# Two attention layers on eight cores: the remainder of the maximum by single columns, and the inverse sums in a PSUM bank

**Profile.** One profiled execution on the slowest core, in us unless ns is written; L12 is line 12 of the kernel. 1 busy time (PEld: TensorE's weight loads), 2 busy tenths in 40 slices (PEclk: granted clock), 3 DMA queues, 4 the chain that ended last, 5 costly groups with the idle time before them and its releaser, 6 DMA issues.

```text
span 931.5 us, 15432 instructions; the slowest of 8 cores (929.0 to 931.5 us)
## 1 busy us (share of the span) xinstructions
PE 851.0 (91%) x6068; PEld 380.3 (41%) x6068; DVE 667.0 (72%) x1089; ACT 526.3 (57%) x888; POOL 570.5 (61%) x351
## 2 busy tenths in 40 slices
PE   5899899899989998989989989989999999999997
PEld 2444366343333333324654435644333333332364
DVE  8788456797888788745676965578887878784533
ACT  6366632366666566565646664325666666666633
POOL 8422333389999999983311224335999999999500
PEclk8699999799999999999999999997999999999999
DMA  4000000000000000000100000000000000000001
GB/s 108 0 1 1 1 23 0 1 1 2 2 1 1 14 1 1 1 1 12 23 12 12 1 1 0 1 1 1 1 2 1 1 1 2 1 1 2 1 12 34
DMA packets 3527, 6.63 MB, mean 7 GB/s; under 512 B 1280, under 2 KB 1536, under 8 KB 3456
## 3 DMA queue, kind: packets, MB, share of 16 engines
q1 hardware_dynamic: 3232, 5.61, 2.5%
q10 hardware_dynamic: 224, 0.04, 0.0%
HBM read 3.56 MB, written 2.10 MB: 6 GB/s over the span
## 4 chain that ended last, share of the span: by engine, by line
PE 50%; POOL 21%; DVE 16%; ACT 7%; issue 5%; DMA 0%; POOLq 0%; ACTq 0%; DVEq 0%
PE work L648 24%; POOL duos L597 15%; PE acc L648 15%; PE ring L648 10%; ACT probs L1219 5%; DVE mx L1443 4%; DVE mx L1496 4%; POOL quads L600 3%; DVE mx_cols L1457 2%; POOL qall L600 2%; DVE pooled L1475 1%; DVE inv L1514 1%; PE acc L975 1%; DVE y_pad L1549 1%; DVE keys L1701 1%
## 5 line engine op out<-in xcount | busy, mean ns | idle before, releaser
L1219 ACT ACTIVATE probs<-work 128x512 f32<-128x512 f32 x512 | 276.4, 598 | 174.6 <-PE work L648 88.0
L597 POOL TENSOR_TENSOR duos<-probs 128x1024 f32<-128x1024 f32 x120 | 282.9, 2357 | 56.3 <-ACT probs L1219 34.0
L1443 DVE TENSOR_REDUCE mx<-ring 128x1 f32<-128x512 f32 x360 | 236.3, 682 | 82.2 <-PE ring L648 81.6
L648 PE MATMUL acc<-probs,pt_ct 64*64 64x512 f32 x2048 | 288.6, 607 | 5.0 <-ACT probs L1219 0.6
L648 PE MATMUL work<-x_in,keys 64*64 64x512 bf16 x1024 | 172.7, 390 | 23.1 <-ACT probs L1219 21.4
L648 PE MATMUL ring<-keys,x_in 64*64 64x512 bf16 (+1 forms) x656 | 131.3, 400 | 6.3 <-DVE mx L1443 3.1
L1443 DVE TENSOR_REDUCE mx<-work 128x1 f32<-128x512 f32 x152 | 103.5, 681 | 21.9 <-PE work L648 21.7
L648 PEld LDWEIGHTS work<-x_in,keys 64*64 64x64 bf16 x1024 | 55.5, 107 | 150.8 <-ACT probs L1219 79.8
L648 PEld LDWEIGHTS acc<-probs,pt_ct 64*64 64x64 f32 x2048 | 78.6, 133 | 47.5 <-ACT probs L1219 35.1
L623 POOL TENSOR_TENSOR x_in<-part,coarse 64x512 bf16<-64x512 f32 x32 | 43.9, 1371 | 75.2 <-ACT coarse L1133 74.3
L1496 DVE TENSOR_REDUCE mx<-ring 128x1 f32<-128x512 f32 x116 | 76.2, 686 | 19.2 <-PE ring L648 18.4
(11 more groups left out here) (173 smaller groups left out, 1027.5 us busy)
## 6 DMA issues: line engine op xcount, KB each, us to landing
x_in<-in_x SPq DMA_DIRECT2D x8, 256.0 KB, 4.0
out<-quads SPq DMA_DIRECT2D x16, 128.0 KB, 2.4
pc<-in_w_c SPq DMA_DIRECT2D x1, 576.0 KB, 5.1
pc<-in_w_c2p SPq DMA_DIRECT2D x1, 288.0 KB, 5.6
pc<-in_w_c2c SPq DMA_DIRECT2D x1, 288.0 KB, 6.4
idn<-in_ident SPq DMA_DIRECT2D x1, 64.0 KB, 5.5
wi<-in_w_in ACTq DMA_DIRECT2D x1, 32.0 KB, 3.9
proj_v<-in_w_v SPq DMA_DIRECT2D x2, 16.0 KB, 3.7
```

What stands on the lines that cost most here:

```text
L597: nc.gpsimd.tensor_tensor(duos[:, :, :], *halves, ALU.add).then_inc(duo_ready, 1)
L648: return nc.tensor.matmul(o, a, r, start=start, stop=stop)
L1219: nc.scalar.activation(probs[:, t % 8, :], score_bank(c, t), ACT.Exp).then_inc(exp_done, 1)
L1443: v.tensor_reduce(mx[:, par, lt, kc:kc + 1], bank, AX.X, ALU.max).then_inc(max_done, 1)
```

**Old kernel.**

| | us |
|---|---|
| median of 3 runs | 933.15 (933.02 to 988.15) |
| profiled execution | 933.29 |
| its span (slowest core) | 931.5 |
| TensorE matmul busy | 851.0 (91%) |
| VectorE busy | 667.0 (72%) |
| GpSimd busy | 570.5 (61%) |
| ScalarE busy | 526.3 (57%) |
| chain that ended last | TensorE 50%, GpSimd 21%, VectorE 16%, ScalarE 7%, issue 5% |

**Reference program.**

```python
# layer 0
theta = einsum('oc,bchw->bohw', w_theta, x).reshape(b, c8, s)
phi = maxpool2(einsum('oc,bchw->bohw', w_phi, x)).reshape(b, c8, s4)
g = maxpool2(einsum('oc,bchw->bohw', w_g, x)).reshape(b, c2, s4)
beta = softmax(einsum('bcs,bct->bst', theta, phi), axis=-1)
o = einsum('bct,bst->bcs', g, beta).reshape(b, c2, h, w)
x = gamma * einsum('oc,bchw->bohw', w_o, o) + x
# layer 1
p = bn_relu(conv3x3(x, w_pam1), ...)
energy = einsum('nlo,nom->nlm', wq p + bq, wk p + bk)
p = gamma_pa * einsum('ncm,nlm->ncl', wv p + bv, softmax(energy, axis=-1)) + p
c = bn_relu(conv3x3(x, w_cam1), ...)
energy = einsum('ncl,ndl->ncd', c, c)
c = gamma_ca * einsum('ncd,ndl->ncl', softmax(max(energy) - energy), c) + c
feat = bn_relu(conv3x3(p, w_pam2), ...) + bn_relu(conv3x3(c, w_cam2), ...)
out = einsum('oc,nchw->nohw', w_out, feat) + b_out
```

**Modification.** It has three parts. The remainder in `finish_max` is formed by four operations on single columns, each with a column as its scalar operand, in place of one subtraction of two four-column tensors; the sign is turned by a multiplication with -1. The inverse sums of layer 1 are spread by the transpose into the PSUM bank of the sums and not into an SBUF tile, so the product has one operand in PSUM, and the bank comes free for TensorE when the product is done (`u_ready`) and not when the sums are inverted (`total_taken`). The order strings have the fold `T` and the mix `m` at other places: the fold one tile later, the mix one tile earlier, with VectorE's and ScalarE's tokens to match, and the plan holds the sums' bank for 8 uses and not 7.

```diff
-PE_STEP1 = ("P1 x x p x x x w x w x x w x S x w A x x w T x x w x x w x x w x x w m x x w x x w x x w x x w x x w "
+PE_STEP1 = ("P1 x x p x x x w x w x x w x S x w A x x w x T x w x x w x x w x x w x m x w x x w x x w x x w x x w "
              "r x x w")
-ACT_STEP1 = "e k e e e e e e e e e e e e e e e e e e e e e y e e e e e e e e r e e"
-DVE_STEP1 = "u u k u u u u u u u u n0 u c u u u n1 u n2 u u n3 u u u u u u u z u y u u f u u u u u"
+ACT_STEP1 = "e k e e e e e e e e e e e e e e e e e e e e y e e e e e e e e e r e e"
+DVE_STEP1 = "u u k u u u u u u u u n0 u c u u n1 u n2 u n3 u u u u u u u u u z y u u u f u u u u u"
...
-HELD = {'mix': 6, 'sum': 7, 'attn': 2, 'row': 5}
+HELD = {'mix': 6, 'sum': 8, 'attn': 2, 'row': 5}
...
-        inv = sb("inv", [P, CHUNK])
+        inv = sb("inv", [C, CHUNK])
...
                 if kind == "sum":
-                    pe.wait_ge(total_taken, b * NCH + c + 1)
+                    pe.wait_ge(u_ready, step_no(b, 1, c) + 1 + 1)
...
                 dve.wait_ge(mx_step, at + 2)
-                v.tensor_tensor(left, mx1[:, par, :], whole if layer else whole.bitcast(F32),
-                                ALU.subtract).then_inc(mx_ready, 1)
+                for lt in range(QT):
+                    tile = whole[:, lt:lt + 1]
+                    last = v.tensor_scalar(left[:, lt:lt + 1], tile if layer else tile.bitcast(F32),
+                                           mx1[:, par, lt:lt + 1], -1.0, ALU.subtract, ALU.mult)
+                last.then_inc(mx_ready, 1)
...
-                    v.transpose(inv[:, :].rearrange("p (a b) -> p a b", b=32),
+                    v.transpose(sum_bank(c).rearrange("p (a b) -> p a b", b=32),
                                 inv_c[:, :].unsqueeze(2).to_broadcast([P, CHUNK // 32, 32])).then_inc(norm1_step, 1)
...
-                    v.tensor_tensor(normed[:, :], wnum[:, :], inv[:, :], ALU.mult).then_inc(u_ready, 1)
+                    v.tensor_tensor(normed[:, :], sum_bank(c), wnum[:, :], ALU.mult).then_inc(u_ready, 1)
```

More of the change, by code:

```diff
@@ L122 @@
 RINGS0 = [plan_ring0(b) for b in range(B)]
-PE_STEP1 = ("P1 x x p x x x w x w x x w x S x w A x x w T x x w x x w x x w x x w m x x w x x w x x w x x w x x w "
+PE_STEP1 = ("P1 x x p x x x w x w x x w x S x w A x x w x T x w x x w x x w x x w x m x w x x w x x w x x w x x w "
              "r x x w")
-ACT_STEP1 = "e k e e e e e e e e e e e e e e e e e e e e e y e e e e e e e e r e e"
-DVE_STEP1 = "u u k u u u u u u u u n0 u c u u u n1 u n2 u u n3 u u u u u u u z u y u u f u u u u u"
-PE_LAST1 = ("P1 x x p x x x w x w x x w x S x w A x x w T x x w x x w x x w x x w m x x w x x w x x w x x w x x w "
+ACT_STEP1 = "e k e e e e e e e e e e e e e e e e e e e e y e e e e e e e e e r e e"
+DVE_STEP1 = "u u k u u u u u u u u n0 u c u u n1 u n2 u n3 u u u u u u u u u z y u u u f u u u u u"
+PE_LAST1 = ("P1 x x p x x x w x w x x w x S x w A x x w x T x w x x w x x w x x w x m x w x x w x x w x x w x x w "
              "x x w")
-ACT_LAST1 = "e k e e e e e e e e e e e e e e e e e e e e e y e e e e e e e e e e"
+ACT_LAST1 = "e k e e e e e e e e e e e e e e e e e e e e y e e e e e e e e e e e"
 DVE_LAST1 = "k q1 n0 n1 n2 q3 n3 y q5 q7"
-HELD = {'mix': 6, 'sum': 7, 'attn': 2, 'row': 5}
+HELD = {'mix': 6, 'sum': 8, 'attn': 2, 'row': 5}
 def plan_ring1():
```

**Outcome.** New time over old: 0.988, so faster.

| | before | after |
|---|---|---|
| median, us | 933.38 (4 runs), 933.15 without the run of 988.15 | 921.82 (921.65 to 922.05, 4 runs) |
| ratio to 933.15 | 1 | 0.988, 95% interval 0.9867 to 0.9892 |
| span of the profiled execution | 931.5 | 919.9 |
| TensorE / VectorE / GpSimd busy | 851.0 / 667.0 / 570.5 | 846.5 / 651.7 / 566.7 |

The account below looks back on a forecast made before the run. TensorE, idle 0.7 us a round, was taken to bound the first layer's gain, and GpSimd's sums to pace the second layer's attention. 933.15 - 5 - 1 - 0.5 + 0.5 = 927.1 us; predicted 927 us, range 922 to 934.

Parts of the forecast that it names:

- the term for the product of layer 1: Second layer's attention: the product falls from 828 to about 690 ns sixteen times, in a stage GpSimd bounds: about 0.5 us.
- Layer 0: First layer's attention: remainder saves 0.8 us of VectorE, TensorE uses 0.5 us a round; five rounds of two images, 5 us.
- The remainder in layer 1: Second layer's attention: the remainder lies in the chain only in each image's first round, 0.5 us twice, 1 us saved.
- The later release of the sums' bank, and the order: Moving the sums' fold and the mix by a token, and holding the sums' bank longer: plus 0.5 us.
- The strongest way to slower: Sums' bank held some 3.5 us longer; TensorE stalls 0.8 us in 14 rounds, GpSimd's sums slip: 11 us, near 938 us.

**Why the prediction was right on layer 0 and fell short on the whole.**

The kernel went from 933.2 to 921.8 us, 11.3 us, where 927 us was forecast with a range of 922 to 934. The direction and the mechanism of the larger part were right; the term for the product of layer 1, 0.5 us, was too small by a factor of eight or more. Below, layer 0 is the first attention and layer 1 the second, and a round is the work on 512 queries.

**The main cause.** A VectorE operation with two tensor inputs in SBUF and a GpSimd addition that reads SBUF wait for each other, and the change leaves neither the remainder of the maximum nor the normalising product with two such inputs. Where the remainder alone lost its second tensor input, the kernel took 927.7 us (before: 933.1 on that chip); where the changed kernel got only its SBUF operand of the product back, it took 926.6 us in place of 921.8. So the remainder is worth 5.5 us alone and the product's operand 4.8 us in the new order of work; 1.0 us is left between the remainder alone and the kernel that also has the new order, with its later release of the sums' bank. These are the three steps from the kernel before to the changed one, so they make the 11.3 us by themselves; what supports the split is that the rounds changed with each step as in the two traces. With the changed kernel's four column operations made subtractions of two tensors, with a median of 149 ns each, it took 931.1 us: the second tensor input costs the time, and not the length of the operation.

**Layer 0: right, slightly small.** The forecast was that four operations on single columns would take 0.45 us in place of 1.24, that TensorE could use at most the 0.7 us a round for which it was idle, and that it would use 0.5 us in five rounds of each image, 5 us in all. The four take 0.58 us, TensorE's wait of 0.54 us at the row of maxima is gone, its busy time rose from 44.53 to 47.44 us of 48, and the later rounds fell by 0.6 us. They alternate between two lengths, of which the forecast named the shorter: 9.40 to 8.77 us and 10.32 to 9.71 us. In the first image the four rounds so shortened and the stretch behind them, up to the first convolution, gave 3.0 us, which are the forecast's five rounds; the two first rounds gave the other 0.7 us (10.80 and 8.89 us became 9.64 and 9.33), which the forecast had not counted, and the third stayed at 9.55 us. In all layer 0 gave 3.7 and 3.2 us in the two images. The bound by TensorE's idle time was the right one to look for: VectorE's saving of 0.66 us was nearly all usable, and with under 1 us of 48 left idle there was little more to be had from that side.

**The remainder in layer 1: wrong, small.** One us was forecast, from the first round of each image, where the chain of waits ran through the remainder. With the single columns alone layer 1 gained nothing: its first two rounds were 29.8 and 32.4 us in image 0, after 29.4 and 32.4, and 29.3 and 32.4 in image 1, after 29.5 and 32.4. The columns did save time on VectorE, but in both kernels GpSimd goes from addition to addition there with gaps of at most 0.15 us (195 to 240 us and 645 to 690 us). It paces these rounds as well, so a place in the chain of waits was not enough.

**The product in layer 1: the step that failed.** The product of the numerator and the inverse sums was forecast to fall from 828 to about 690 ns, and it fell to 675. For that 0.5 us was counted, because GpSimd's sums bound the stage and "the change leaves them alone". The 828 ns was read as VectorE's own waiting, and only VectorE's side was priced. The same collision cost GpSimd 0.33 us: an addition of 1.60 us in place of 1.27 in twelve of fourteen rounds, 4.0 us, on the very engine that bounds the stage. The rounds fell from 31.3 to 31.0 us. With the inverse put back in SBUF and all else kept, the twelve additions of 1.60 us and the rounds of 31.3 us were back; with the single columns alone they had never gone. The term was 0.5 us; the additions alone make 4.0 us of it, and putting the operand back cost 4.8 us. The trace before had the evidence in it, in two of its costliest groups (busy us and mean ns behind the first bar):

```profile
L600 POOL TENSOR_TENSOR quads<-duos 128x512 f32<-128x512 f32 x64 | 83.2, 1300 | 5.0
L600 POOL TENSOR_TENSOR qall<-duos 128x512 f32<-128x512 f32 x56 | 76.9, 1374 | 4.4
```

These are additions of one shape, and undisturbed they take 1.27 us. In the changed kernel the means are 1270 and 1340 ns. So the excess on `quads` was all the product's, and on `qall` a third of it; the rest is four additions of 2.13 to 2.37 us in the last rounds of the images, which the change leaves as they were.

**The later release of the sums' bank, and the order: no cost.** The strongest way to slower was that TensorE would stall 0.8 us in each of 14 rounds, since the bank is now held until the product is made. It does wait for the product, in twelve rounds and 5.1 us in all, 0.4 us each, but the wait never reaches GpSimd, whose gaps stay at 0.18 us or less. Apart from the first round of image 0 (30.1 us after 29.4) no layer-1 round of the changed kernel is longer than before, and the kernel with the new order, the new release and the inverse in SBUF was 1.0 us faster, not slower, than the one with the single columns alone, where 0.5 us had been counted against them. Which of order, plan and release gives that 1.0 us was not separated and stays open. As for the order itself, the diff has TensorE's mix `m` one score tile later, not earlier (19 tokens `x` before it in place of 18), like the fold; it is ScalarE's `y` and VectorE's `n1` to `n3` that stand earlier.

The Trainium skill, in SBUF — State Buffer, section "Who interferes with whom", says that a VectorE instruction with two SBUF inputs contends with a GpSimd instruction that reads SBUF, that one with at most one SBUF input outside the two-port modes does not, and that the order of issue decides who is blocked. This case shows all three: the remainder was blocked (1.24 us instead of 0.17), the product with an operand in PSUM was not (0.68 us over a running addition), and where the product with both inputs in SBUF was issued first and still at work when an addition came, the addition was the one that took longer (1.60 us instead of 1.27).

**What to carry to other kernels.**

Where VectorE and GpSimd work side by side, look for VectorE operations whose duration varies for one shape, and for GpSimd operations of one shape with two durations: the two belong together, and the one to price is the one on the engine that bounds the stage. Moving one of the two inputs to PSUM, or making it a per-partition scalar, freed both engines here, the first with a product of 675 ns where it was 828, the second with four operations of 0.58 us for one of 0.17 that no longer waited. Shortening the operation was no cure, as it waited all the same.

**What the runs showed of the hardware that was not expected.**

A scalar operation on one column with a column of SBUF as its scalar takes 206 ns, and four in a row end after 0.58 us; the one-column operation with a constant took 134 ns, on which the forecast of 0.45 us rested. A subtraction of two one-column tensors takes 149 ns where nothing is in its way, less than the scalar form, and up to 1932 ns where GpSimd is.

A product of 512 columns with both inputs in SBUF can stand 2.43 us in the trace as busy, when issued early in a 2.34 us GpSimd addition, while its work is 0.68 us. VectorE's busy time thus holds waiting that no idle time shows.

The changed kernel still has such meetings. In the last round of each image VectorE adds exponentials too, from SBUF, and there a GpSimd addition of 512 columns took 2.14 us:

```profile
399.30 2.75 DVE L1478 TENSOR_TENSOR pooled<-probs 128x1024 f32<-128x1024 f32 x1 [4.08 <-ACT probs L1219]
```
```profile
401.04 2.14 POOL L600 TENSOR_TENSOR qall<-duos 128x512 f32<-128x512 f32 x1
```

What their removal would be worth was not tried.
